# Another order of the units in two wide attentions, products of constants ahead of three stages' first work, and clears taken buffer by buffer

## What was changed

`ticks` takes a rank for each part of a tick instead of a yes or no. In both wide attentions the transpose of the maxima (mT) comes first in its tick, the transpose of the row sums (sT) behind the other units' parts, and the stage behind last; in kind 2 mT is moved from tick 6 to tick 7. `warm` issues n products of two constant bf16 tiles (128 x 128 and 128 x 512) into a bank that has just been taken and is overwritten by the real product; it is called ahead of the first transposes and products of both narrow attentions and of the expert stage. `pool_clear` clears the buffers of the narrow attentions in the order in which sequences use them, and ScalarE and GpSimd wait for the buffers of their sequence alone.

```diff
@@ -94,8 +94,7 @@
         return self.out[self.table[name][0]]
 
 
-def ticks(items, first=None):
-
+def ticks(items, rank=None):
 
 
     todo, live, tick, out = sorted(items, key=lambda g: g[:2]), [], 0, []
@@ -109,8 +108,8 @@
             g[1] += 1
             if g[1] == parts:
                 live.remove(g)
-        if first is not None:
-            now.sort(key=lambda w: not first(w[0], w[2]))
+        if rank is not None:
+            now.sort(key=lambda w: rank(w[0], w[2]))
         out += now
         tick += 1
     return out
@@ -144,7 +143,7 @@
             self.tk = {"qk": 0, "turn": 6, "mx": 9, "v": 12, "mT": 15, "st": 17, "pv": 20, "sT": 21, "out": 22}
         else:
             first, last, unit = 6, 5, 14
-            self.tk = {"turn": 0, "v": 2, "mx": 4, "mT": 6, "st": 8, "pv": 11, "sT": 12, "out": 13}
+            self.tk = {"turn": 0, "v": 2, "mx": 4, "mT": 7, "st": 8, "pv": 11, "sT": 12, "out": 13}
         self.apart = (self.tk["st"] - self.tk["mx"]) // 4
         self.zT_at, self.sn_at = (6, 8) if kind == 0 else (4, 99)
         items = []
@@ -155,7 +154,8 @@
         if behind is not None:
             behind.ring = self.G
             items += [(16 * b + first + 12 + unit, 2, "behind", (behind, b), behind.PARTS) for b in range(NSEQ)]
-        self.order = ticks(items + [(at, 3, "load", (ld,), ld.parts) for at, ld in loads])
+        items += [(at, 3, "load", (ld,), ld.parts) for at, ld in loads]
+        self.order = ticks(items, self.rank)
         sb = K.scratch
         self.zT = [sb(f"zT{s}_{i}", [128, 512], F32R) for i in range(3)]
         self.QH, self.QL, self.KH, self.KL = (
@@ -213,6 +213,12 @@
 
         n = k - self.tk.get(name, 99)
         return n if 0 <= n < {"qk": 2, "turn": 2, "mx": 2, "st": 2}.get(name, 1) else None
+
+    def rank(self, name, k):
+
+        if name == "unit" and k == self.tk["mT"]:
+            return 0
+        return 2 if name == "unit" and k == self.tk["sT"] else 3 if name == "behind" else 1
 
     def half(self, h):
 
@@ -875,9 +881,11 @@
         self.K, self.s, self.kind = K, s, kind
         if kind == 1:
             self.tk = {"zT": 5, "lt": 8, "raw": 11, "kz": 14}
+            self.idle = {"zT": 16, "lt": 5, "raw": 4, "turn": 16}
             first = 14
         else:
             self.tk = {"zT": 5, "raw": 8, "v": 9}
+            self.idle = {"zT": 45, "raw": 5, "turn": 20}
             first = 11
         items = []
         for b in range(NSEQ):
@@ -887,7 +895,7 @@
             items.append((8 * b + first + 6 + 21, 2, "final", (b,), 4))
         items += [(at, 3, "load", (ld,), ld.parts) for at, ld in loads]
         self.order = ticks(items)
-        self.dve_order = ticks(items, lambda name, k: name == "unit" and k in (3, 4))
+        self.dve_order = ticks(items, lambda name, k: not (name == "unit" and k in (3, 4)))
         sb = K.scratch
         self.zT = [sb(f"zT{s}_{i}", [128, 512], F32R) for i in range(2)]
         self.z = [sb(f"z{s}_{i}", [128, 2, 128], F32) for i in range(2)]
@@ -948,18 +956,21 @@
         K, s, kind, zT, tk = self.K, self.s, self.kind, self.zT[b % 2], self.tk
         if k == tk["zT"]:
             ps = K.ps.take(pe, self.G, "zT", s, b)
+            self.pe_idle(pe, ps, "zT", b)
             pe.wait_ge(K.zs, K.nb[s] + 2 * b + 2)
             for i in range(2):
                 p = K.tr(ps[:, 128 * i:128 * i + 128], self.z[b % 2][:, i, :])
             p.then_inc(K.ps.full_of("zT", s, b), 1)
         if kind == 1 and k == tk["lt"]:
             ps = K.ps.take(pe, self.G, "lt", s, b)
+            self.pe_idle(pe, ps, "lt", b)
             pe.wait_ge(*K.ps.read("zT", s, b))
             K.weights(pe, "s")
             K.mm3(ps[:, 0:256], K.W(K.wS, 1024, 128), (zT[:, 0:256], zT[:, 256:512])).then_inc(
                 K.ps.full_of("lt", s, b), 1)
         if kind == 1 and k == tk["raw"]:
             ps = K.ps.take(pe, self.G, "raw", s, b)
+            self.pe_idle(pe, ps, "raw", b)
             pe.wait_ge(*K.ps.read("lt", s, b))
             lt = self.lt[b % 2]
             for i in range(2):
@@ -989,10 +1001,16 @@
                           (zT[:, 128 * i:128 * i + 128], zT[:, 256 + 128 * i:384 + 128 * i]), K.W(K.wS, 256, 128))
             p.then_inc(K.ps.full_of("v", s, b), 1)
 
+    def pe_idle(self, pe, ps, name, b):
+        if b == 0:
+            self.K.warm(pe, ps, self.idle[name])
+
     def pe_turn(self, pe, b, parts, *name):
 
         K = self.K
         ps = K.ps.take(pe, self.G, *name)
+        if name[0] == "kz" and name[2] == 0:
+            self.pe_idle(pe, ps, "turn", b)
         pe.wait_ge(*K.ps.read("raw", self.s, b))
         pe.wait_ge(self.qk8, b + 1)
         for i in range(2):
@@ -1142,7 +1160,7 @@
             if b >= 3:
                 ac.wait_ge(*K.ps.filled("q2", s, 4 * (b - 3) + 3))
             ac.wait_ge(*K.ps.filled("raw", s, b))
-            ac.wait_ge(self.clear, len(self.V) + len(self.qa) + len(self.ka))
+            ac.wait_ge(self.clear, min(3 * b + 3, 10))
             rq, rk = self.raw(b)
             for t in range(2):
                 e.activation(self.qa[b % 3][:, t, :, 0:8], rq[:, t], ACT.Copy)
@@ -1309,7 +1327,7 @@
                         self.pool_back(po, b + 4)
                 if k == self.tk["raw"]:
                     qa, ka = self.qa[b % 3], self.ka[b % 3]
-                    po.wait_ge(self.clear, len(self.V) + len(self.qa) + len(self.ka))
+                    po.wait_ge(self.clear, min(3 * b + 3, 10))
                     po.wait_ge(self.hi_in, b + 1)
                     e.tensor_copy(ka[:, :, :, 8:16], ka[:, :, :, 0:8])
                     e.tensor_copy(qa[:, :, :, 16:24], qa[:, :, :, 0:8])
@@ -1322,19 +1340,21 @@
     def pool_clear(self, po):
 
         e, kind = po.e, self.kind
-        for v in self.V:
+        if kind == 3:
+            e.memset(self.row[:, 512:640], 1.0).then_inc(self.one_in, 1)
+        for i in range(4):
+            if i < 3:
+                q, k = self.qa[i], self.ka[i]
+                e.memset(fv(q[:, :, :, :].rearrange("p t h c -> p (t h c)")), 0.0).then_inc(self.clear, 1)
+                n = po.step(e.memset(fv(k[:, :, :, :].rearrange("p t h c -> p (t h c)")), 0.0))
+                po.after(n)
+                e.memset(fv(k[:, :, :, 24:25].rearrange("p t h c -> p (t h) c")), 1.0).then_inc(self.clear, 1)
+            v = self.V[i]
             n = po.step(e.memset(v[:, :, :].rearrange("p t c -> p (t c)"), 0.0))
             po.after(n)
             o = v[:, :, 8:9] if kind == 1 else v[:, :, 0:144].rearrange("p t (h c) -> p t h c", c=9)[:, :, :, 8]
             e.memset(o, 1.0).then_inc(self.clear, 1)
-        for q in self.qa:
-            e.memset(fv(q[:, :, :, :].rearrange("p t h c -> p (t h c)")), 0.0).then_inc(self.clear, 1)
-        for q in self.ka:
-            n = po.step(e.memset(fv(q[:, :, :, :].rearrange("p t h c -> p (t h c)")), 0.0))
-            po.after(n)
-            e.memset(fv(q[:, :, :, 24:25].rearrange("p t h c -> p (t h) c")), 1.0).then_inc(self.clear, 1)
         if kind == 3:
-            e.memset(self.row[:, 512:640], 1.0).then_inc(self.one_in, 1)
             for b in range(1, 4):
                 self.pool_back(po, b)
 
@@ -2005,6 +2025,7 @@
         pe.wait_ge(self.n_in, 1)
         K.acc(ps[0:8, 0:1], K.cst[:, 24:32], self.c[:, 1:2], start=True).then_inc(K.ps.full_of("first"), 1)
         ps = K.ps.take(pe, self.G, "tab")
+        K.warm(pe, ps, 7)
         pe.wait_ge(self.ae_in, 2)
         K.acc(ps[0:1, 0:48], K.cst[:, 34:35], self.ae[:, 3:5, :].rearrange("p a j -> p (a j)"), start=True).then_inc(
             K.ps.full_of("tab"), 1)
@@ -2021,6 +2042,8 @@
     def pe_turn(self, pe, j):
         K = self.K
         ps = K.ps.take(pe, self.G, "zT", self.s, j)
+        if j < 2:
+            K.warm(pe, ps, (20, 10)[j])
         pe.wait_ge(self.z_in[j % 4], 16 * (j // 4 + 1))
         for i in range(2):
             p = K.tr(ps[:, 128 * i:128 * i + 128], self.zt[j % 4][:, i, :])
@@ -2396,6 +2419,12 @@
 
     def acc(self, o, l, r, start=False):
         return self.te.matmul(o, l, r, start=start, stop=True, skip_group_check=True)
+
+    def warm(self, pe, ps, n):
+
+        pe.wait_ge(self.masks_in, 2)
+        for i in range(n):
+            self.te.matmul(ps[:, :], self.identb[:, :], self.mk[:, 0:4, :].rearrange("p a b -> p (a b)"), start=True, stop=True)
 
     def tr(self, o, i):
         return self.te.transpose(o, i, self.ident[0:i.shape[0], 0:i.shape[0]])
```

## The program it belongs to

```python
x = x + attn0(layernorm(x))   # 16 heads of 64, unit-length q and k, two null keys, distance bias, causal
x = x + ffn0(layernorm(x))    # 128 -> 512 -> 128, gelu
x = x + attn1(layernorm(x))   # latent of 64; 16 query heads of 8, one shared k and v, causal
x = x + ffn1(layernorm(x))    # ternary weights, 128 -> 512 -> 512 -> 512 -> 128
x = x + attn2(layernorm(x))   # 16 heads of 64, biases, no mask
x = x + ffn2(layernorm(x))    # 8 experts, each token goes to the one of its largest gate logit
x = x + attn3(layernorm(x))   # 16 heads of 8, causal with a window of 128
x = x + ffn3(layernorm(x))    # r = sigmoid(xr W_r), out = r * (relu(xk W_k)**2 W_v)
# an attention: softmax(q k^T * scale + mask) v, heads side by side, times W_out
```

## Baseline

| what | value |
|---|---|
| time, median of 3 runs | 2975.31 us (2975.08 to 2978.95) |
| profiled execution | 2972.95 us, span 2971.3 us, granted clock 0.941 |
| TensorE busy in the span | 2527.8 us (85%) |
| VectorE, ScalarE, GpSimd busy | 57%, 51%, 49% |
| 150 to 600 us (wide attention, kind 0) | TensorE busy 449.86 of 450 us, granted clock 1.00 |
| 1800 to 2200 us (wide attention, kind 2) | TensorE busy 336.02 of 400 us, granted clock 0.97 |
| 930 to 975 us (narrow attention, kind 1, start) | granted clock 0.50 |
| 2340 to 2350 us (expert stage, start) | TensorE busy 1.33 of 10 us, granted clock 0.50 |
| 2460 to 2480 us (narrow attention, kind 3, start) | TensorE busy 5.48 of 20 us, granted clock 0.50 |

### Its profile

How to read it: one execution, slowest core, us unless ns; L and a number is a source line. 1 busy time by engine, 2 the same in 40 slices (tenths; PEclk the granted TensorE clock), 3 DMA queues, 4 the chain that set the end, 5 groups by cost and what they waited for, 6 DMA issues and landing times. The chain is left out here.

```text
span 2971.3 us, 63022 instructions
## 1 busy us (share of the span) xinstructions
PE 2527.8 (85%) x24681; PEld 1918.8 (65%) x24681; DVE 1695.8 (57%) x4432; ACT 1501.1 (51%) x3177; POOL 1456.5 (49%) x2283
## 2 busy tenths in 40 slices
PE   4999999999976888799988888888888685888855
PEld 4888888888854555577766666666666483555533
DVE  4666666666655677554445555555555213555548
ACT  3666666666633667544444444444444232555531
POOL 4777777777765444343313333333333215554454
PEclk8999999999987999999999999999999797999976
DMA  3780000000001000000000000000000260000000
GB/s 101 252 293 2 2 2 2 2 2 2 2 1 47 2 2 2 1 20 1 1 3 3 3 5 3 5 3 5 3 5 3 80 186 19 7 7 5 1 1 29
DMA packets 22969, 82.68 MB, mean 28 GB/s; under 512 B 4082, under 2 KB 10868, under 8 KB 21652
## 3 DMA queue, kind: packets, MB, share of 16 engines
q1 hardware_dynamic: 19524, 71.44, 7.4%
q0 software_dynamic: 3152, 7.21, 0.8%
HBM read 71.44 MB, written 46.79 MB: 40 GB/s over the span
## 5 line engine op out<-in xcount | busy, mean ns | idle before, releaser
L813 POOL TENSOR_TENSOR XR<-XR,T 128x256 f32<-128x256 f32 x512 | 374.7, 732 | 593.6 <-DVE T L696 563.4
L577 ACT ACTIVATE P<-ps 128x384 f32<-128x384 f32 (+1 forms) x512 | 250.8, 542 | 321.3 <-PE ps L2398 321.2
L2398 PE MATMUL ps<-P,V 128*64 128x256 f32 (+3 forms) x4096 | 355.0, 363 | 13.8 <-DVE O L1281 12.0
L1271 DVE TENSOR_REDUCE qa<-ps 128x2 fp32r<-128x512 f32 x256 | 176.5, 689 | 209.2 <-PE ps L2398 208.3
L1194 ACT ACTIVATE P<-ps 128x768 f32<-128x768 f32 x256 | 207.7, 812 | 147.9 <-PE ps L2398 144.6
L2398 PEld LDWEIGHTS ps<-P,V 128*64 128x64 f32 (+1 forms) x4096 | 193.8, 128 | 132.8 <-issue 38.0
L2398 PE MATMUL ps<-mk,identb 128*128 128x256 bf16 (+1 forms) x1024 | 201.5, 300 | 60.1 <-DVE qa L1272 58.8
L1362 POOL TENSOR_SCALAR_AFFINE_SELECT P<-P 128x512 f32<-128x512 f32 x256 | 163.3, 638 | 136.8 <-ACT P L1194 136.7
L707 DVE TENSOR_REDUCE sm<-ps 128x2 f32<-128x512 f32 (+1 forms) x256 | 130.8, 553 | 145.4 <-PE ps L2398 145.4
L683 DVE TENSOR_REDUCE nm<-ps 128x2 fp32r<-128x512 f32 x256 | 164.5, 685 | 63.8 <-PE ps L2398 63.8
L824 POOL TENSOR_TENSOR ss<-ss,nhalf 128x16 f32<-128x16 f32 x64 | 188.6, 2947 | 5.3
(11 more groups left out here) (310 smaller groups left out, 7320.7 us busy)
## 6 DMA issues: line engine op xcount, KB each, us to landing
rows_i<-in_zero SPq DMA_DIRECT2D x16, 1208.0 KB, 31.2
rows_o<-in_zero SPq DMA_DIRECT2D x16, 1208.0 KB, 78.7
w<-in_m_w SPq DMA_DIRECT2D x23, 578.0 KB, 4.0
zt<-rows_i SPq DMA_DIRECT2D x23, 128.0 KB, 3.1
rows_o<-yo POOLq DMA_DIRECT2D x23, 128.0 KB, 3.8
stg<-in_t_w SPq DMA_DIRECT2D x11, 256.0 KB, 2.7
XR<-in_x SPq DMA_DIRECT2D x4, 512.0 KB, 8.5
out<-XR SPq DMA_DIRECT2D x8, 256.0 KB, 2.0
```

The source lines that it names most:

```text
L577: e.activation(self.P[at % 6][:, :], K.ps.ap("st", s, g, h)[:, 0:self.w], ACT.Exp, bias=0.0, scale=1.0 if kind == 0 else 0.125).then_inc(K ...
L813: p = po.e.tensor_tensor(x, x, self.T[g % 2][:, par, pr], ALU.add)
L1271: e.tensor_reduce(nm[:, 1], ps[:, :, 0:256], X, ALU.max, negate=True)
L2398: return self.te.matmul(o, l, r, start=start, stop=True, skip_group_check=True)
```

## Timing with the edit

Change in run time: -4.0%.

| | before | changed |
|---|---|---|
| median of 4 runs | 2975.19 us | 2855.41 us |
| range | 2974.09 to 2978.95 us | 2852.47 to 2857.74 us |
| span and granted clock of the profiled execution | 2971.3 us, 0.941 | 2852.6 us, 0.953 |
| TensorE busy in the span | 2527.8 us (85%) | 2533.9 us (89%) |

The ratio is 0.9595, with a 95% interval of 0.9578 to 0.9611: 119.8 us less. TensorE's busy time looks unchanged, but the changed kernel's holds 148 products of constants that the kernel before doesn't have.

A forecast was written before the change was run, and what follows sets the result against it. TensorE was taken as the busiest engine, yet waiting in the second wide attention. Gains of 73 + 20 + 15 + 6 + 2 less 5 make 111 us; less 10, 2975 becomes 2874 us, between 2845 and 2920.

The forecast's parts named there:

- The maxima: Second wide attention: of TensorE's 99.3 us of waits for the row maxima some 26 us stay, so 73 us go.
- The row sums: Second wide attention: moving the row sums' transpose behind the scores saves about 20 us of 22.7 us of waits.
- The clock: Second wide attention: an estimated ten losses of about 1.5 us at the lower clock level go, 15 us.
- The deduction: Whole sum: 10 us taken off the gain for waits that come up elsewhere.
- The first wide attention: TensorE stays busy throughout, so the same order gives nothing there, and up to 5 us may be lost.
- The products of constants in the first narrow attention: At its start they fill waits; some 40 us run at clock 0.50; if it holds only partly, 6 us gained.
- The expert stage and the second narrow attention: The expert stage's start gives 2 us, the second narrow attention nothing.
- GpSimd chain: Second narrow attention: its first turn waits for GpSimd's clears and gathers, which keep their length, so no gain.
- waiting for fewer cleared buffers: Narrow attentions: clearing buffer by buffer brings under 1 us.

## Afterwards

### Why the prediction was right, and where its terms were off

The main cause of the 119.8 us is the order in which TensorE and VectorE issue their work in the second wide attention (kind 2). That stage, taken from ScalarE's first to its last copy of the transposed maxima (MT), fell from 778.8 to 660.2 us, 118.6 of the trace's 118.7 us: TensorE stood still in it for 31.9 us instead of 127.8, and was busy for 628.3 us instead of 651.0. With nothing but this stage's new order on the kernel before, the time was 2858.21 us against 2979.93 us, a ratio of 0.9584 (0.9567 to 0.9602), where the whole change has 0.9595 (0.9578 to 0.9611). Undone one at a time, its three parts that count cost 38.5, 32.1 and 31.1 us, 101.7 of the 118.6 us.

**The maxima.** The prediction took the waits for the row maxima from 99.3 to 26 us, a gain of 73 us, by the value products ahead of the transpose and the routing work behind the reductions. Measured over the whole stage they fell from 105.3 to 31.4 us, 73.9 us. Both halves were right: with the transpose put back at tick 6 alone the stage took 38.5 us more, with the routing work put back alone 31.1 us more. The Trainium skill, in "PSUM — Partial Sum Buffer", section "Engine vs sequencer instructions", says that the queues of the other engines are strictly first in, first out and that matmuls start in program order; the traces agree, since each wait went or came back with what stood ahead of it in the list. Putting the transpose first in its tick, which the change does too, is worth nothing: without it the kernel took 2853.36 us, and 31.4 us of waits for the maxima became 30.3 us of waits for the copy of the transposed maxima.

**The row sums.** About 20 us was forecast for moving their transpose behind the scores. With only that undone the stage took 32.1 us more: TensorE stood still for 20.9 us more, and was busy for 11.2 us more with the same work at the same granted clock of 1.00. The prediction read the idle entries alone, 22.7 us in its window. The wait cost more than its entry: one of 0.51 us lengthened the way to the next scores by 0.63 us, since the products behind it no longer started before those ahead had ended. That this makes up all of the 11.2 us, 0.17 us a unit, is inferred from one place in each of the two timelines. It is no rule for every wait: with the transpose of the maxima back at tick 6 TensorE stood still for 44.9 us more, and the stage took only 38.5 us more.

**The clock.** Forecast: 15 us, from ten losses of 1.5 us. The trace before has fifteen waits of about 3 us or more in this stage and ten stretches at the lower level, 39.9 us together; the changed kernel has no wait over 1.3 us and one such stretch, 3.4 us. Half of the difference, 18 us, is what they can have cost a busy TensorE at most, and the P,V products alone, which come soon after the long waits, fell from 135.1 to 121.2 us. This step was right in kind and near in size. With the routing work ahead of the reductions again, fifteen waits of 2.3 to 3.2 us came back, and with them a granted clock of 0.98; with waits up to 1.8 us and no longer the clock stayed at 1.00.

**The deduction.** 10 us were taken off for waits that would come up elsewhere in the stage. None did. These 10 us, and the 10.6 us by which the stage's 118.6 us exceed the 73 + 20 + 15 = 108 us of its three terms, are the bulk of what lies between 2874 and 2855.4 us, which is 18.6 us; the missing gain of the first narrow attention goes the other way.

**The first wide attention.** A loss of up to 5 us was allowed there. The trace has +4.2 us, but with its old order it took 763.2 us in another run, against 760.7 us before, and with the new order 762.3 to 764.9 us in five. No effect of the order is shown, which fits a stage whose TensorE is busy throughout.

**The products of constants in the first narrow attention.** This term of the prediction failed: it expected 6 us, and about 1 us is all that can be seen. The way from the last MT of the first wide attention, through the feed-forward block, to the first V of this attention went from 108.1 to 107.4 us, and the attention from 262.0 to 261.9 us. Over all traces the way to its first lt took 99.7 and 99.9 us without the products and 98.9 to 99.3 us with them, and from there to its last lt 262.0 and 263.1 us without and 261.9 to 264.0 us with them. The products did keep the clock up for a while. Stretches of the changed kernel:

```profile
932.00:941.00 9.00, 5.79 (x19) 2.84 (x20) 2.92 (x10) 2.37 (x9) 6.37 (x16) 0.64 0.21 58
941.00:948.00 7.00, 3.02 (x18) 1.69 (x15) 0.42 (x1) 1.80 (x4) 4.01 (x5) 0.98 0.39 112
948.00:979.00 31.00, 25.65 (x151) 15.94 (x155) 17.97 (x47) 15.07 (x38) 13.87 (x24) 0.50 0.22 69
```

Before, the 50.7 us from 926.2 to 976.9 us all ran at 0.50, where the prediction had some 40; now 31 us do, and a part of the 9 us from 932 us. But what the stage waits for at its start is another engine. The timeline of the changed kernel:

```profile
924.50 3.62 PE L2427 MATMUL ps<-mk,identb 128*128 128x512 bf16 x16
...
936.10 0.66 PE L2430 MATMUL ps<-ident,z 128*128 128x128 f32 x2 [3.21 <-DVE z L2451]
936.56 5.97 PE L2427 MATMUL ps<-mk,identb 128*128 128x512 bf16 x16
...
938.62 0.63 ACT L2225 ACTIVATE wB<-stg 128x512 fp32r<-128x512 f32 x1 [6.09 <-DMA stg<-in_t_w]
...
941.12 0.16 POOL L1334 MEMSET qa<- 128x32 f32 x1
...
942.36 0.38 PE L2430 MATMUL ps<-ident,ka 128*128 128x128 f32 x2
```

ScalarE reaches its first copies of q and k only after it has waited 6.09 us for a weight of the feed-forward block that comes next (wB from in_t_w), whose load stands ahead in its list, and GpSimd's last step for qa ends at 941.28 us. The sixteen products ahead of the transpose started after a 3.21 us wait, at the lower level, took 5.97 us instead of the 3.62 us of the sixteen before, and let the transpose of k start only at 942.36 us, 1.08 us after its input was there. That is 110.2 us after the last MT of the wide attention, and it was 109.9 us before. What the clock gave up to there, this took back, and after 948 us the clock was low again. The Trainium skill, in "TensorE: Matmul & The Clock Gate", Part 1, "Wait — 56ns, not 53.3ns?", gives 426.7 ns from start to start for 512 columns at the lower level and 215.7 ns at the upper. The trace agrees with both: the first sixteen, of which one by itself takes 0.38 us, came every (3.62 - 0.38) / 15 = 0.216 us, and the weight loads of the slow ones started at 936.99, 937.41, 937.84 and 938.26 us.

**The expert stage and the second narrow attention.** Forecast were 2 us and nothing. From the last MT of the second wide attention to VectorE's last yo, the end of the expert stage, the time went from 139.6 to 137.1 us, but this is no effect shown: in four more runs with the products, their wide attention in slightly other orders, it took 137.9 to 142.9 us, and 141.8 us in one without them. The products did work where they stand, as the first sixteen products of the first block of tokens took 3.62 us instead of 4.93; later in the stage TensorE waits for the experts' weights, 9.6 us in all before and 11.1 us now.

The second narrow attention took 364.3 and 364.5 us from there to its last V. Its first products with the cleared row do start earlier, 16.0 us after the last yo instead of 19.0, since this row is now cleared first. Still its first transpose of k has the same place, 29.9 us after the last yo before and 30.1 us now. Its first transpose of all, that of z, comes later, at 13.2 us instead of 11.4. VectorE's z works beside the clears of q and k, which now come first:

```profile
2345.79 0.94 POOL L1348 MEMSET qa<- 128x1024 f32 x1
2345.79 1.91 DVE L2451 TENSOR_SCALAR z<-XR,stat 128x128 f32<-128x128 f32 x1 [0.53 <-POOL stat L2445]
2346.68 0.94 POOL L1349 MEMSET ka<- 128x1024 f32 x1
```

The same z took 0.35 us in the kernel before, whose small clears of V stood there, and in the run without the new order of the clears; in all five traces with it z took 1.91 us. This costs nothing that shows, as the transpose of k waits for GpSimd anyway. The changed kernel's timeline shows the GpSimd chain that the prediction named:

```profile
2353.87 1.09 POOL L1367 DMA_INDIRECT back<-rows_o,place  x1
...
2362.75 0.96 POOL L1367 DMA_INDIRECT back<-rows_o,place  x1 [0.30 <-issue]
2363.72 0.41 POOL L1332 CAST ka<-ka 128x256 fp32r<-128x256 f32 x1
...
2364.70 0.66 PE L2430 MATMUL ps<-ident,ka 128*128 128x128 f32 x2 [6.98 <-POOL qa L1334]
```

All clears and eight gathers stand ahead of the first cast in GpSimd's list, so waiting for fewer cleared buffers frees nothing.

### What to carry to other kernels

Where TensorE waits once in each unit for another engine, put work that is ready ahead of the waiting instruction, and take from that engine's list what stands ahead of the awaited result; the gain is read well from the waits, plus the time at the lower clock level that follows the longest of them, but check it against TensorE's busy time in the stage. Don't stop at an instruction's place within its tick: the next wait may only take its turn, as the wait for the maxima became one for their copy. Products that keep the clock up brought nothing here where another engine or a load set the pace; count them so that they end before the awaited input is there also when they run at half speed.

### What the runs showed of the hardware that was not expected

- A short wait of TensorE can cost more than its idle entry: 0.63 us for one listed with 0.51 us, and in the stage as a whole 32.1 us where the listed waits grew by 21.6 us and TensorE's busy time by 11.2 us. It need not: waits for the maxima that grew by 46.8 us lengthened the stage by 38.5 us.
- In this stage 78.2 us of waits none of which was over 1.8 us left the granted clock at 1.00; 56.6 us of them, fifteen of which were of 2.3 to 3.2 us, came with 0.98.
- The same sixteen constant products took 3.62 us or 5.97 us, by the clock level that they found.
- VectorE's z on 128 x 128 float32 took 0.35 us with GpSimd's small clears beside it, and 1.91 us with two clears of 128 x 1024 beside it; it ended at 2347.70 us, as the second clear did at 2347.62 us.
